# Value tiles of the local attention aligned to each query tile's keys: three value chunks for one batch row, the third of 64 tokens

**Profiler page.** The page is one execution under the profiler, slowest core; times in us unless marked ns, Lnnn a source line. Parts: engine busy times, 40 slices in busy tenths (PEclk is TensorE's granted clock), DMA queues, the critical chain, the costliest instruction groups (busy, mean ns, idle before and its releaser), DMA issues. The chain is left out here.

```text
span 3712.7 us, 53429 instructions
## 1 busy us (share of the span) xinstructions
PE 3111.6 (84%) x18921; PEld 1845.3 (50%) x18921; DVE 2566.5 (69%) x6148; ACT 2194.3 (59%) x4819; POOL 1491.7 (40%) x1308
## 2 busy tenths in 40 slices
PE   3678698989898899899998978868888888888886
PEld 1244274748455555445555434536655566454343
DVE  3879977473888776667778898987555535565563
ACT  2444446243566677567776756847757566566663
POOL 2545555443455563214656555554321231102120
PEclk9789999999999999999999998989999998987886
DMA  5122142323200010210100012233541444312310
GB/s 211 44 76 64 51 121 66 90 60 90 60 26 1 1 31 9 73 51 14 49 1 22 15 32 74 83 90 104 158 110 55 115 134 112 82 38 48 74 27 6
DMA packets 193603, 238.31 MB, mean 64 GB/s; under 512 B 36985, under 2 KB 154169, under 8 KB 191289
## 3 DMA queue, kind: packets, MB, share of 16 engines
q1 hardware_dynamic: 169016, 157.43, 15.0%
q0 software_dynamic: 24320, 77.47, 7.0%
HBM read 183.61 MB, written 53.74 MB: 64 GB/s over the span
## 5 line engine op out<-in xcount | busy, mean ns | idle before, releaser
L370 ACT ACTIVATE scratch<-psum 128x512 f32<-128x512 f32 (+8 forms) x1812 | 838.6, 495 | 812.3 <-PE psum L326 674.3
L326 PE MATMUL psum<-scratch 128*128 128x128 f32 (+15 forms) x8016 | 939.7, 323 | 112.1 <-ACT scratch L370 40.0
L460 POOL TENSOR_TENSOR scratch<-scratch 128x512 f32<-128x512 f32 (+3 forms) x536 | 688.1, 1297 | 707.9 <-PE psum L326 237.8
L370 ACT ACTIVATE scratch<-scratch 128x255 f32<-128x255 f32 (+10 forms) x1368 | 623.6, 480 | 533.6 <-DVE scratch L405 235.7
L326 PEld LDWEIGHTS psum<-scratch 128*128 128x128 f32 (+9 forms) x8016 | 598.6, 148 | 465.4 <-issue 224.7
L326 PE MATMUL psum<-scratch,w_constants 128*128 128x512 f32 (+2 forms) x848 | 449.3, 625 | 31.3 <-ACT scratch L370 17.9
L362 ACT ACT_TABLE_LOAD x333 | 427.2, 1283 | 37.9 <-PE psum L326 23.1
L405 DVE TENSOR_TENSOR_SCAN scratch<-scratch 128x512 f32<-128x512 f32 x256 | 418.8, 1637 | 14.2 <-POOL scratch L460 13.8
L342 PE MATMUL psum<-w_constants,scratch 128*128 128x128 f32 (+2 forms) x1880 | 316.5, 288 | 89.3 <-DVE scratch L392 36.8
L392 DVE TENSOR_TENSOR scratch<-scratch,psum 128x512 f32<-128x512 f32 (+2 forms) x532 | 309.0, 586 | 116.7 <-PE psum L326 78.9
L326 PE MATMUL psum<-scratch,w_early 128*128 128x512 f32 (+11 forms) x912 | 303.1, 469 | 79.0 <-DVE scratch L392 52.8
(11 more groups left out here) (106 smaller groups left out, 4230.5 us busy)
## 6 DMA issues: line engine op xcount, KB each, us to landing
scratch<-b_out SPq DMA_DIRECT2D x80, 384.0 KB
slots_out<-scratch SPq DMA_DIRECT2D x112, 128.0 KB, 3.2
q_stack<-scratch SPq DMA_DIRECT2D x72, 192.0 KB, 3.1
scratch<-q_out SPq DMA_DIRECT2D x96, 96.0 KB
scratch<-slots_in SPq DMA_DIRECT2D x16, 512.0 KB
q_out<-scratch SPq DMA_DIRECT2D x40, 192.0 KB, 4.0
scratch<-slots_in SPq DMA_DIRECT2D x16, 448.0 KB
scratch<-q_stack SPq DMA_DIRECT2D x24, 288.0 KB
```

The source lines that it names most:

```text
L326: return self.engine.matmul(out, lhsT, rhs, start=start, stop=stop, **kw)
L370: return self.engine.activation(out, src, function, **kw)
L460: return self.engine.tensor_tensor(out, a, b, op)
```

**Starting point.**

| | before |
|---|---|
| time, median of 3 | 3714.02 us (3707.97 to 3714.55) |
| the profiled execution: its time, its span | 3714.02 us, 3712.7 us |
| granted TensorE clock, mean | 0.934 |
| busy over the span: TensorE, VectorE, ScalarE, GpSimd | 84%, 69%, 59%, 40% |

**Computes.**

```python
def local_attention(q, k, v):            # WINDOW = 64
    ...
    sim = jnp.einsum('bhwid,bhwjd->bhwij', bq, bk)
    mask = (i < j) | (i > j + WINDOW) | (j == -1)
    sim = jnp.where(mask, -jnp.finfo(sim.dtype).max, sim)
    attn = jax.nn.softmax(sim, axis=-1)
    out = jnp.einsum('bhwij,bhwjd->bhwid', attn, bv)
    ...
def _layer(x, wqkv, ...):
    h = shift_token(x)
    qkv = h @ wqkv                       # 128 -> 3 * 512, 8 heads of 64
    q, k, v = jnp.split(qkv, 3, axis=-1)
    ...
    o = local_attention(q, k, v)
    x = x + o @ wo
    ...
x = x + _L1_ffn_ref(_layernorm(x, axis=-1), ...)   # twice in the network, 2 layers each
```

**Modification.** For t = 1 the units use value tiles laid out by their own keys: tokens 64 to 191 (chunk 1, 128 tokens) and 192 to 255 (chunk 2, 64 tokens). Chunk 0 (tokens 0 to 127) serves t = 0. So tile 1 of a batch row now has two value projections in the same bank, the second one of 64 tokens, after the eviction of the first; ScalarE evicts chunks 0 and 1 and VectorE chunk 2. The probabilities of t = 1 start at column 0 of their buffer, the second transpose of each head takes 64 columns instead of 128, and the products take 128 keys first and 64 keys (on partitions 0 to 63) second. The first unit's scores wait for chunk 2.

```diff
--- before.py
+++ after.py
@@ -2499,7 +2499,7 @@
 
 
 
-    CHUNKS = {0: [(0, slice(0, P))], 1: [(0, slice(P // 2, P)), (1, slice(0, P))]}
+    CHUNKS = {0: [(0, P)], 1: [(1, P), (2, 64)]}
 
     def __init__(self, b, tag, ready, t, u, buf, m, sums, factor, q, k, v, o):
         self.factor, self.factor_ready = factor, b["rope", "factor", (tag[0], "q", tag[1], t)]
@@ -2512,8 +2512,8 @@
         banks = b.a, b.b
         self.S = [v2(bank[:, 0:2 * nk], nk) for bank in banks]
         self.turned = [v2(bank[:, 0:2 * width], width) for bank in banks]
-        half = self.half = v2(buf, BANK)
-        self.p = half[:, :, self.lo:self.lo + 2 * nk].rearrange("p i (j k) -> p i j k", k=nk)
+        half = v2(buf, BANK)
+        self.p = half[:, :, 0:2 * nk].rearrange("p i (j k) -> p i j k", k=nk)
         self.pt = half[:, :, 0:2 * width].rearrange("p i (j k) -> p i j k", k=width)
         self.pv = b.a[:, 0:2 * P]
 
@@ -2535,18 +2535,17 @@
         for j in range(2):
             e.wait_ge(*(yield b["p", tag, j]))
             for i in range(2):
-                for c, _ in self.chunks:
-                    first = j * self.nk + c * P
-                    last = e.transpose(self.turned[i][:, j, self.at[c] * P:(self.at[c] + 1) * P], self.half[:, i, first:first + P], b.c["ident"])
+                for c, (_, size) in enumerate(self.chunks):
+                    last = e.transpose(self.turned[i][0:size, j, self.at[c] * P:(self.at[c] + 1) * P], self.p[:, i, j, c * P:c * P + size], b.c["ident"])
         last.then_inc(*b.post("turn", "p_turned", tag))
         for i in range(2):
             e.wait_ge(*(yield b["pt", tag, i]))
         for j in range(2):
-            for c, rows in self.chunks:
+            for c, (vc, size) in enumerate(self.chunks):
                 for i in range(2):
                     head = 4 * self.u + 2 * j + i
-                    last = e.matmul(self.pv[i * HD:(i + 1) * HD, j * P:(j + 1) * P], self.v[rows, c, head * HD:(head + 1) * HD],
-                                    self.pt[rows, i, j, self.at[c] * P:(self.at[c] + 1) * P],
+                    last = e.matmul(self.pv[i * HD:(i + 1) * HD, j * P:(j + 1) * P], self.v[0:size, vc, head * HD:(head + 1) * HD],
+                                    self.pt[0:size, i, j, self.at[c] * P:(self.at[c] + 1) * P],
                                     start=(c == 0), stop=(c == len(self.chunks) - 1), skip_group_check=True)
         last.then_inc(*b.post("pv", tag))
 
@@ -2631,7 +2630,7 @@
                                           cos_t[kind][:, t:t + 1, :], sin_t[kind][:, t:t + 1, :], *works[t], ss[t])
                 for u in range(2):
                     n = 2 * t + u
-                    free = [b["maxima", "masked", (d, bt, *divmod(n - 1, 2)), 1]] if n else [b["value", d, bt, 0], b["value", d, bt, 1]]
+                    free = [b["maxima", "masked", (d, bt, *divmod(n - 1, 2)), 1]] if n else [b["value", d, bt, 0], b["value", "values", d, bt]]
                     if n >= 2:
                         free.append(b["o", (d, bt, *divmod(n - 2, 2))] if n % 2 == 0 else b["added", d, bt, t - 1])
                     self.units[bt, n] = LocalUnit(b, (d, bt, t, u), free, t, u, bufs[n % 2], *small[n % 2], ss[t], self.q, self.k, self.v, self.o)
@@ -2641,6 +2640,14 @@
         self.norm = layer_norm(b, ("ff", d), b["shifted", "shifted_2", d], self.h, self.h, w[f"ln_g{d}"], w[f"ln_b{d}"])
         self.gate = b.take(len(self.sizes), COLS)
         b.used = mark
+
+    FIRST_TOKEN = (0, 64, 192)
+
+    def value_chunks(self, i):
+        return [(c, first, min(P, TOKENS - first)) for c, first in enumerate(self.FIRST_TOKEN) if (c > 0) == i]
+
+    def value_key(self, bt, c):
+        return ("value", "values", self.d, bt) if c == 2 else ("value", self.d, bt, c)
 
     def done(self):
         return self.b["layer_out", self.d]
@@ -2687,9 +2694,12 @@
         b, d, bank = self.b, self.d, self.banks[t]
         yield from self.keys[bt, t].pe(e)
         yield from self.queries[bt, t].pe(e)
-        first = bt * TOKENS + t * P
-        e.wait_ge(*(yield b["q", d, bt, t]))
-        e.matmul(bank, self.h[:, first:first + P], self.w[f"wqkv{d}"][:, 2 * self.inner:3 * self.inner]).then_inc(*b.post("proj", "proj_v", d, bt, t))
+        before = b["q", d, bt, t]
+        for c, first, n in self.value_chunks(t):
+            t0 = bt * TOKENS + first
+            e.wait_ge(*(yield before))
+            e.matmul(bank[0:n, :], self.h[:, t0:t0 + n], self.w[f"wqkv{d}"][:, 2 * self.inner:3 * self.inner]).then_inc(*b.post("proj", "proj_v", d, bt, c))
+            before = b[self.value_key(bt, c)]
 
     def act(self, e):
         b, d, w, T2 = self.b, self.d, self.w, TOKENS // P
@@ -2716,8 +2726,10 @@
         e.wait_ge(*(yield b["turn", "turned", (d, "k", bt, t)]))
         e.activation(self.k[:, :, t * P:(t + 1) * P], v2(bank, P), ACT.Copy).then_inc(*b.post("k", d, bt, t))
         yield from self.queries[bt, t].act(e)
-        e.wait_ge(*(yield b["proj", "proj_v", d, bt, t]))
-        e.activation(self.v[:, t, :], bank, ACT.Copy).then_inc(*b.post("value", d, bt, t))
+        for c, first, n in self.value_chunks(t):
+            if c < 2:
+                e.wait_ge(*(yield b["proj", "proj_v", d, bt, c]))
+                e.activation(self.v[0:n, c, :], bank[0:n, :], ACT.Copy).then_inc(*b.post(*self.value_key(bt, c)))
 
     def dve(self, e):
         b, d, w, T2 = self.b, self.d, self.w, TOKENS // P
@@ -2768,6 +2780,10 @@
         yield from self.queries[bt, t].dve(e)
         e.wait_ge(*(yield b["turn", "turned", (d, "q", bt, t)]))
         e.tensor_copy(self.q[:, :, t * P:(t + 1) * P], v2(bank, P)).then_inc(*b.post("q", d, bt, t))
+        for c, first, n in self.value_chunks(t):
+            if c == 2:
+                e.wait_ge(*(yield b["proj", "proj_v", d, bt, c]))
+                e.tensor_copy(self.v[0:n, c, :], bank[0:n, :]).then_inc(*b.post(*self.value_key(bt, c)))
 
     def pool(self, e):
         for bt in range(PER_STREAM):
```

**Estimate beforehand.** The prediction took TensorE as the fullest engine from 990 to about 2755 us, counted about 80% of 19.5 us of added projections, and summed 3714 + 15 = 3729 us, with a range of 3704 to 3754 us.

**After the run.** New time over old: 1.008, so slower.

| | before | changed |
|---|---|---|
| time, median | 3707.97 us (3707.11 to 3714.55, 5 runs) | 3739.61 us (3732.49 to 3747.53, 5 runs) |
| ratio to before, 95% interval | | 1.008 (1.0061 to 1.0097) |
| span of the profiled execution | 3712.7 us | 3740.4 us |
| TensorE: busy, idle | 3111.6, 601.1 us | 3130.3, 610.1 us |
| VectorE busy | 2566.5 us | 2584.6 us |

The changed kernel is 0.8% slower, by 31.6 us of the medians. At 0.32 us of busy time for each filler (172.1 us for 533) up to some 37 us that it counts as idle were busy, an estimate. So the rows do not show that TensorE idled more.

What follows compares the result with a forecast made beforehand.

Steps and rivals of the forecast that it cites:

- The direction, and what bounds the stage: From 990 to about 2755 us TensorE is fullest, matmuls busy 91% then 82%; slower given 0.65.
- One more projection counted as 0.61 us, 19.5 us in all: Added value projections on TensorE, one per layer and batch row: 32 x 0.61 = 19.5 us.
- Half the output columns save nothing: Added projection with 64 output columns: narrowness saves nothing, as 128 columns took 0.617 us and 85 took 0.603 us.
- Transposes and value products pay nothing back: Transposes still move 128 columns (280 against 284 ns with 8 stationary columns); value matmuls keep numbers and depths; nothing saved.
- The copy at most 0.68 us: Added 64x512 copy out of PSUM on VectorE: at most 0.68 us each, 22 us in all.
- A stream's own chain: Each stream's chain grows by 8 x (0.61 + 0.68 + some 0.2) = 12 us, partly covered by other streams.
- About 80% of TensorE's added work counts: Of TensorE's added 19.5 us about 80% becomes time, 15 us; the rest falls into gaps and filler matmuls.
- The fillers: Filler matmuls on TensorE, 66.7 us here, were to absorb part of the added 19.5 us.
- The luck of the order as the way to the other side: Shifted order of all four streams closes some of TensorE's 224 us idle, perhaps 3698 us; faster given 0.17.

Runs made afterwards that it cites:

- the order without the work: Changed kernel's order and fillers kept, the 32 second projections, 32 copies and their waits left out of the program; 3720.63 us, ratio 1.0017.

**Why the prediction held, and which of its terms did not.**

Main cause: the changed kernel is slower because it does 32 more float32 projections on TensorE, each with a copy behind it on VectorE. With the order of instructions kept to the last filler, leaving these projections and copies out took a kernel that has the changed kernel's order and added work from 3745.7 to 3720.6 us, 25.1 us less. The remaining 8.4 us above the kernel before (3712.3 us in the same runs) are the new order, not work.

The time fell within the range, 10.6 us above the forecast of 3729 us, but the change itself was 31.6 us where 15 us were forecast. The forecast stood on 3714 us for the kernel before, whose median over five runs is 3708 us; that made the miss look 6 us smaller in the time than it was in the change.

1. The direction, and what bounds the stage: right. TensorE is the fullest engine where the local attentions run (88% busy from 959 to 2392 us in the order without the work). With the projections alone left out the kernel took 3721.7 us, with the copies alone left out 3744.2 us; without either it took 3720.6 us.
2. One more projection counted as 0.61 us, 19.5 us in all: wrong, and the largest miss. The listing of groups counts instructions, and a float32 projection is two. The 32 projections are 64 instructions and were busy for 34.2 us, 1.07 us each. The trace of before showed it already: 384 instructions of 197.5 us in all, for 192 projections, give 1.03 us each. The mean of one instruction (616 ns) is more than half of that, because the records of the two instructions overlap.
3. Half the output columns save nothing: right, in the changed kernel a projection took 1.07 us with 64 and with 128 output columns.
4. Transposes and value products pay nothing back: right. The mean of a transpose with 64 stationary columns was 288 ns, with 128 it was 296 ns. With the units of before in the changed kernel's order the time was 1.0079 of before, with the new units 1.008.
5. The copy at most 0.68 us: right, it took 678 ns for 64 partitions. A stream's own chain, said to grow by 12 us, grows by 8 x (1.07 + 0.68 + some 0.2) = 15.6 us in the same sum with the measured projection. No run measured a stream's chain by itself.
6. About 80% of TensorE's added work counts: nearly right in the order that was measured, where 25.1 of 34.2 us, 73%, came out as time. In a stretch with the same instructions around it, TensorE was busy 30.5 us more and idle 5.4 us less. The fillers were named as what would make room too, and that failed: counted by their weight loads they were 633 before and 648 after, and 206 and 205 from 990 to 2755 us. In another order of the changed kernel, made by changing one of the durations that the order is made by (the assumed delay between a semaphore and VectorE, 34 in place of 33 ns), the same stretch grew by only 10.2 us with the work (1415.6 against 1405.4 us, one pair of traces), so the share seems to depend on the order.
7. The luck of the order as the way to the other side, put at 3698 us without a sum: the mechanism was right, and larger than said. The same change of 1 ns, with no work changed but the number of fillers, put the kernel before at 0.9932 of its time (3692.2 us) and the changed kernel at 0.9891 (3675.9 us); 32 ns put the kernel before at 1.0022. In the order that was measured it came out as 8.4 us against the change, within that scatter. So the measured 0.8% is the price of the work and one draw of the order; that the changed kernel is slower is a fact of this order, and the forecast of the time was good partly by luck, because the missing 14.7 us of TensorE and the unforeseen 8 us of order fell within its range.

What stays open: why one order is better than another. The number of fillers changes with it, and the mean granted clock of the profiled executions ran from 0.920 to 0.937 over three orders of the kernel before. In the order of 34 ns the work's price (0.3% by the medians, with intervals that overlap) was not settled either. The split of the 25.1 us between projection and copy is loose too: by medians 24 and 1 us, by single traces 16 and 10 us.

**What to carry to other kernels.**

Before a mean of the profile is multiplied by a number of operations, divide the count of the group by the operations that the program issues: here 384 instructions for 192 projections, and the price of one is the busy time over operations, 1.03 us, not the mean of 0.62 us. Compare the count of matmul records with that of weight loads before two traces are set against each other: here 115 filler matmuls were missing from one of them, and what had been 15 fillers more looked like 100 fewer. Where a program's order is made by a planner, every edit also draws a new order, so compare with the order held fixed (count the work, don't issue it), and draw a few orders of both versions before a difference under 1% is put down to the edit.

**What the runs showed that was not expected.**

A change of 1 ns in one of the durations that the order is made by, with no work changed but the number of fillers, moved the kernel before by 20 us and the changed kernel by 64 us, where 32 projections and 32 copies cost 25 us. A copy of 64 x 512 out of PSUM took 678 ns, one of 128 x 512 took 679 ns and one of 128 x 256 took 415 ns, so VectorE's time went by the columns and not by the partitions.
